# Softmax's division moved behind the output projection, and the low parts of rotated keys and queries moved to GpSimd

## The chip, the cores and the metric

The kernel runs on one core of a Trainium2 chip. The metric is the device time of one execution in microseconds; a version's time is the median of several executions. The engines are named as the profile names them: PE is TensorE (PEld its weight loads), DVE is VectorE, ACT is ScalarE, POOL is GpSimd, and SP issues most transfers.

## The reference

One layer on 1024 tokens of 256 features: half a mixture-of-experts block, attention, and half a mixture-of-experts block again, each on the layer-normed x and added to x. The change lies in the attention. It has 16 heads. A score is a gated mix of two products, a plain one (64 features) and one of rotated queries and keys (128 features):

```python
qs = (x @ wq_sem).reshape(b, sl, H, DS)
ksem = (x @ wk_sem).reshape(b, sl, H, DS)
qg = _rope((x @ wq_geo).reshape(b, sl, H, DG))
kg = _rope((x @ wk_geo).reshape(b, sl, H, DG))
v = (x @ wv).reshape(b, sl, H, DV)
scores = g * sem_scores + (1.0 - g) * geo_scores
scores = jnp.where(causal[None, None], scores, NEG_INF)
attn = jax.nn.softmax(scores, axis=-1)
out = jnp.einsum('bhqk,bkhd->bqhd', attn, v).reshape(b, sl, H * DV)
return out @ wo
```

## The kernel before

**Phases.** A first expert phase, the attention phase (from about 126 us), and a second expert phase (from about 670 us). Attention is written by hand: each engine has its own program, and semaphores tie them together. Nothing is scheduled by a planner; an engine does its instructions in the order in which they are written.

**Groups and steps.** The 16 heads go in 8 groups of two (`hh` 0 and 1); the first and the last group are written out, six run in a loop of three turns with two groups each (`par` 1 and 0, the halves of double buffers). In a group each head goes through 8 tiles of 128 queries; step (hh, i) is tile i. Tile i has i + 1 key tiles, since it is causal.

**A tile's way.** TensorE makes the scores in PSUM (tile `S`), two steps ahead. VectorE adds the mask and takes the row minimum of the negative (`lows`, L1359). ScalarE takes the exponential and its row sum (`exps`, L1231, row sum in `total`). VectorE takes 1 / total (`inverse`, L1365, four columns in turn). GpSimd multiplies the row of probabilities by it (`normalize`, L1184). TensorE transposes it in batches of up to four blocks (L1500) into one of two PSUM banks `TR`. Since every float32 product is made of three products of rounded parts, ScalarE copies a batch rounded into the high part of `pt` (`round_transposed`, L1240), and VectorE subtracts that for the low part (`rest_transposed`, L1370); only then is the `TR` bank free for the next batch but one. After tiles 3 and 7 TensorE multiplies by the values (task PV), ScalarE and VectorE split that too (L1290, L1409), and TensorE projects it with wo (task W, two chunks of two query tiles each), which VectorE adds to x (`project_add`, L1377).

**Tasks beside the steps.** The table `BESIDE` gives for each step two lists of tasks, one ahead of the transposes, one behind. X projects the rotated features of the next group; S the plain ones; V the values; G, of each half of 512 tokens, makes the two parts of the rotated features: ScalarE rounds (L1276) and VectorE subtracts (L1399), each twice. In between lies the rotation itself, six instructions of GpSimd (`rope_ops`, L1097 to L1109; `ROPE_OPS` tells at which steps). SP then moves the parts into the key and query tile `qk` (`move_geo`, eight transfers a half), and ScalarE's next X that writes the same buffer (`at_rot`) waits for these. GpSimd also makes the low parts of the weights (`split`, L1177), behind ScalarE's rounding (L1296). In the prologue (`PRO`) rotation and G of the first half are VectorE's alone; those of the second half use `probs` as a buffer.

All engines wait in the order of their own program: what stands behind a waiting instruction waits with it.

Of the kernel before, what the change touches and what calls it, by code (L numbers as in the profile page):

```python
# [7 lines left out]
ALU = mybir.AluOpType  # L8
# [6 lines left out]
X = mybir.AxisListType.X  # L15

P = 128
N, D = 1024, 256
NT, KD = N // P, D // P
# [18 lines left out]
QT = 4  # L38
# [8 lines left out]
def wait_apart(engine, sem, value, passed):  # L47

    engine.wait_ge(sem, value)
    if not isinstance(value, int):  # L50
        engine.sem_inc(passed, 1)
# [210 lines left out]
def ffn_phase(nc, name, kept, x, xh, xl, consts, w_ffn, w_router, bias, xn_dram, y_dram, x_in, x_out, consts_in=None, start=None):  # L262
# [613 lines left out]
    (1, 3): ([("S", 1, 0)], []),  # L876
    (1, 4): ([("S", 1, 1)], []),
    (1, 5): ([("W", 1, 1), ("G", 1)], [("PV", 2)]),
    (1, 6): ([], []),
    (1, 7): ([("W", 2, 0)], [("W", 2, 1)]),  # L880
}

ROPE_OPS = {(0, 1): (0, 0, 4), (0, 2): (0, 4, 6), (1, 1): (1, 0, 2), (1, 2): (1, 2, 4), (1, 3): (1, 4, 6)}


# [96 lines left out]
def attention_phase(nc, name, ffn_sems, start, x, consts, w_qk, w_v, w_o):  # L982

    with ExitStack() as ctx:
# [21 lines left out]
        total = a.sb("total", [P, 4])  # L1006
        inv = a.sb("inv", [P, 4])

        passed_pool = a.sem("passed_pool")
        passed_act = a.sem("passed_act")  # L1010
# [12 lines left out]
        rope_step = a.sem("rope_step")  # L1023
        geo_hi = a.sem("geo_hi")
        geo_lo = a.sem("geo_lo")
        geo_moved = [a.sem(f"geo_moved{half}") for half in range(2)]
# [3 lines left out]
        inv_ready = a.sem("inv_ready")  # L1030
        probs_ready = a.sem("probs_ready")
        tr_ready = a.sem("tr_ready")
# [7 lines left out]
        def tile_of(g, hh, i):  # L1040
            return 2 * NT * g + NT * hh + i
# [4 lines left out]
        def probs_of(i, n):  # L1046
            at, _ = P_SLOT[i]
            return probs[:, at:at + n]

        def scores_of(i, n):  # L1050
# [75 lines left out]
        def _(sp):  # L1126
# [9 lines left out]
            def move_geo(g, par, half):  # L1136

                cols = slice(half * HALF, (half + 1) * HALF)
                turned, _, _ = rope_buffers(2 * g + half)
                for which in range(2):  # L1140
                    sp.wait_ge(geo_lo, 2 * (2 * g + half) + which + 1)
                    for block_ in range(4):
                        is_k, hh = divmod(block_, 2)
                        to = HALF_G * which + (DS if hh == 0 else 0)
                        sp.dma_start(qk[to:to + HALF_G, par, is_k, hh, :, cols].bitcast(F32),
                                     turned[HALF_G * block_:HALF_G * (block_ + 1), 2 * which:2 * which + 2, :])\
                          .then_inc(geo_moved[half], 16)
# [26 lines left out]
        def _(pool):  # L1174
# [3 lines left out]

            def normalize(tile):
                g, hh, i = tile  # L1180
                T = tile_of(g, hh, i)
                wait_apart(pool, inv_ready, T + 1, passed_pool)
                row = probs_of(i, (i + 1) * P)
                pool.tensor_scalar(row, row, inv[:, i % 4:i % 4 + 1], 1.0, ALU.mult, ALU.mult)\  # L1184
                    .then_inc(probs_ready, 1)

            pool.sem_clear(ffn_sems)
            for part in (LO, HI):
                for G in range(2):
                    at = pt_col(G, QT * G + 3, 2)  # L1190
                    pool.memset(pt[:, part, at:at + P].bitcast(F32), 0.0).then_inc(pt_zero, 1)
            rope_ops(pool, 1, 1, 0, 6)
            split(wqk_hi, wqk_lo, 2, wqk[:, LO, :], raw_qk[:], wqk[:, HI, :])
            for i in range(2):
                normalize((0, 0, i))

            def group(g, par, first, last):
                for hh in range(2):
                    for i in range(NT):
                        tile = ahead(hh, i, g, last)  # L1200
                        if tile is not None:
                            normalize(tile)
                        if not last and (hh, i) in ROPE_OPS:
                            half, start, stop = ROPE_OPS[hh, i]
                            rope_ops(pool, 2 * g + 2 + half, half, start, stop)
                        if (hh, i) == O_SPLIT:
                            split(wo_hi, wo_lo, g + 1, wo[:, LO, :], raw_vo[:], wo[:, HI, :])
                        if (hh, i) == W_SPLIT and not last:
                            split(wqk_hi, wqk_lo, g + 3, wqk[:, LO, :], raw_qk[:], wqk[:, HI, :])
                            split(wv_hi, wv_lo, g + 2, wv[:, LO, :], raw_vo[:], wv[:, HI, :])  # L1210

# [142 lines left out]
        def _(dve):  # L1354
# [6 lines left out]

            def inverse(tile):
                g, hh, i = tile
                dve.wait_ge(exp_done, tile_of(g, hh, i) + 1)
                dve.reciprocal(inv[:, i % 4:i % 4 + 1], total[:, i % 4:i % 4 + 1]).then_inc(inv_ready, 1)  # L1365

# [6 lines left out]

            def project_add(m, bank, G, c):
                dve.wait_ge(m_ready, m + 1)
                at = x[:, QT * G + 2 * c:QT * G + 2 * c + 2, :].rearrange("p t d -> p (t d)")
                dve.tensor_tensor(at, M[:, bank, :], at, ALU.add).then_inc(m_read, 1)  # L1377

            def task(t, g, par, m, n_hi, bank):
                proj = M[:, bank, :] if bank is not None else None  # L1380
                if t[0] == "S":
# [11 lines left out]
                    op.then_inc(m_read, 1)  # L1393
                if t[0] == "G":
                    r = 2 * g + t[1]
                    turned, _, _ = rope_buffers(r)
                    for which in range(2):
                        dve.wait_ge(geo_hi, 2 * r + which + 1)
                        dve.tensor_tensor(turned[:, 2 * which, :], turned[:, 2 * which, :], turned[:, 2 * which + 1, :],  # L1399
                                          ALU.subtract).then_inc(geo_lo, 1)  # L1400
                if t[0] == "V":
# [9 lines left out]
                if t[0] == "W":  # L1411
                    project_add(m, bank, t[1] % 2, t[2])

# [10 lines left out]
            for i in range(2):  # L1424
                inverse((0, 0, i))

            def group(g, par, first, last):
                def beside(tasks):
                    for t in tasks:
                        if absent(t, first, last) or t[0] == "X":  # L1430
                            continue
                        nxt = t[0] in "SG"
                        m = chunk_index(g, t, first, last) if t[0] == "W" else None
                        n_hi = split_index(g, t, first, last) if t[0] in ("V", "S") else None
                        bank = None if t[0] == "G" else bank_of(t, first, last)
                        task(t, g + 1 if nxt else g, 1 - par if nxt else par, m, n_hi, bank)

                for hh in range(2):
                    for i in range(NT):
                        tile = ahead(hh, i, g, last)  # L1440
                        for part in range(4):
                            if tile is not None and LOWS_AT[hh, i] == part:
                                lows(tile)
                            if tile is not None and INVERSE_AT[hh, i] == part:
                                inverse(tile)
                            if part == 1:
# [13 lines left out]
            for c in range(2):  # L1460
                project_add(m_end + c, (END_BANK + 1 + c) % 2, 1, c)

        @block.tensor
        def _(pe):
# [27 lines left out]
            def transposes(g, hh, i):  # L1492
                pe.wait_ge(probs_ready, tile_of(g, hh, i) + 1)
                row = probs_of(i, (i + 1) * P)
# [202 lines left out]
```

## Time and profile before

| | us |
|---|---|
| median of 3 runs | 790.46 |
| lowest, highest | 788.62, 793.78 |
| the profiled execution | 788.66 |
| its span (first to last instruction) | 786.9 |
| mean granted TensorE clock | 0.917 of full speed |

The profile is of one execution. Times in it count from the span's start. An instruction's line is that of the kernel before; in the changed kernel lines are up to 17 smaller or 6 larger. The granted clock is 1.00 at 2.4 GHz and 0.50 at 1.2 GHz; between them it is a mean over a stretch.

### The profile page before, as it was taken

Reading aid. Unit: us, or ns where it says so; the run is one execution under the profiler, and the core shown is the slowest. Engines: PE = TensorE matmul, PEld = TensorE weight load, DVE = VectorE, ACT = ScalarE, POOL = GpSimd, SP = SyncE. Lnnn points to the kernel's source line nnn. Section 1 sums busy time; section 2 is a strip of 40 time slices with the busy share of each in tenths; the row PEclk is TensorE's granted clock in tenths of the full one; section 3 lists DMA queues with packets and bytes.
Section 4 is the critical chain, followed back from the end, with each engine's and each line's share of the span. In section 5 each row is a group of like instructions: output and inputs, shape, how many; then the busy total and the mean of one; then the engine's idle time right before and its main releaser. Section 6 shows DMA issues by size and latency. Waiting matters only on the chain. (4 is left out here: it accounts for less than half of the span.)

```text
span 786.9 us, 13103 instructions
## 1 busy us (share of the span) xinstructions
PE 667.7 (85%) x3792; PEld 582.2 (74%) x3792; DVE 516.8 (66%) x1251; ACT 395.5 (50%) x880; POOL 349.0 (44%) x355
## 2 busy tenths in 40 slices
PE   4799936599799799969979978997997998779990
PEld 4688824488698698869869866986986897668870
DVE  6734385776966857856785783769568676773344
ACT  4244322575656647626564662656556464335430
POOL 1276171563651843626276171636618121037425
PEclk9789976699999899979999997999999999679996
DMA  8756431520302112031130203203021100845734
GB/s 302 288 140 152 104 101 47 134 54 14 95 6 62 45 51 68 1 97 28 40 77 18 67 14 83 54 14 94 0 68 32 37 0 1 296 153 161 137 107 140
DMA packets 37260, 66.56 MB, mean 85 GB/s; under 512 B 5904, under 2 KB 18064, under 8 KB 37072
## 3 DMA queue, kind: packets, MB, share of 16 engines
q1 hardware_dynamic: 32688, 53.42, 22.8%
q0 software_dynamic: 4512, 12.33, 7.4%
q8 instruction: 39, 0.64, 0.4%
q14 instruction: 21, 0.17, 0.1%
HBM read 37.68 MB, written 11.27 MB: 62 GB/s over the span
## 5 line engine op out<-in xcount | busy, mean ns | idle before, releaser
L1184 POOL TENSOR_SCALAR at_probs<-at_probs,at_inv 128x128 f32<-128x128 f32 (+7 forms) x128 | 95.6, 747 | 263.9 <-DVE at_inv L1365 263.8
L1231 ACT ACTIVATE at_probs<-at_S,at_low 128x128 f32<-128x128 f32 (+7 forms) x128 | 95.0, 742 | 59.0 <-DVE at_low L1359 58.7
L1500 PE MATMUL at_TR<-all_consts,at_probs 128*128 128x128 f32 x576 | 91.9, 291 | 36.2 <-DVE at_pt L1370 32.4
L1370 DVE TENSOR_TENSOR at_pt<-at_TR,at_pt 128x512 fp32r<-128x512 f32 (+1 forms) x192 | 100.9, 551 | 19.6 <-ACT at_pt L1240 17.7
L1359 DVE CUSTOM_DVE_ANT_0 at_S<-at_S,st_mask 128x128 f32<-128x128 f32 (+7 forms) x128 | 96.8, 756 | 15.1 <-PE at_S L1469 12.7
L1500 PEld LDWEIGHTS at_TR<-all_consts,at_probs 128*128 128x128 f32 x576 | 72.2, 150 | 46.4 <-DVE at_pt L1370 32.1
L1240 ACT ACTIVATE at_pt<-at_TR 128x512 fp32r<-128x512 f32 (+1 forms) x192 | 87.3, 488 | 35.0 <-PE at_TR L1500 34.5
L447 POOL DMA_INDIRECT f_rows<-xn_dram,f_sources x62 | 59.5, 960 | 82.9 <-DVE f_sources L630 56.9
L1467 PE MATMUL at_S<-at_qk 128*128 128x512 f32 (+1 forms) x192 | 74.5, 388 | 6.6 <-issue 6.5
L1467 PE MATMUL at_M<-at_pt,at_v 128*128 128x512 f32 x192 | 67.8, 353 | 0.9 <-DVE at_pt L1370 0.9
L1468 PE MATMUL at_S<-at_qk 128*128 128x512 f32 (+1 forms) x192 | 68.2, 355 | 0.0
L1469 PE MATMUL at_S<-at_qk 128*128 128x512 f32 (+1 forms) x192 | 68.2, 355 | 0.0
L803 PE MATMUL f_bank<-f_w_routed,f_xt 128*128 x248 | 66.1, 390 | 0.7 <-ACT f_xt L502 0.7
L1469 PE MATMUL at_M<-at_pt,at_v 128*128 128x512 f32 x192 | 66.5, 346 | 0.0
L1468 PE MATMUL at_M<-at_pt,at_v 128*128 128x512 f32 x192 | 66.4, 346 | 0.0
L1467 PE MATMUL at_M<-all_xh,st_wqk 128*128 128x512 f32 x128 | 55.9, 437 | 10.2 <-DVE at_qk L1391 6.8
L657 DVE TENSOR_TENSOR f_b_hid<-f_bank,f_b_silu 128x128 f32<-128x128 f32 x62 | 18.1, 291 | 62.0 <-ACT f_b_silu L508 62.0
L1468 PE MATMUL at_M<-all_xl,st_wqk 128*128 128x512 f32 x128 | 53.6, 419 | 0.0
L1469 PE MATMUL at_M<-all_xh,st_wqk 128*128 128x512 f32 x128 | 53.1, 415 | 0.0
L464 POOL DMA_INDIRECT f_rows<-y_dram,f_slots x32 | 31.2, 976 | 45.3 <-DMA y_dram<-f_rows 36.2
L1409 DVE TENSOR_TENSOR at_ot<-at_M,at_ot 128x512 fp32r<-128x512 f32 x31 | 21.1, 681 | 45.5 <-ACT at_ot L1290 45.5
L803 PEld LDWEIGHTS f_bank<-f_w_routed,f_xt 128*128 128x128 f32 x248 | 43.8, 196 | 4.9 <-issue 1.3
(190 smaller groups left out, 1730.1 us busy)
## 6 DMA issues: line engine op xcount, KB each, us to landing
at_qk<-at_rot SPq DMA_DIRECT2D x120, 128.0 KB, 2.4
f_w_routed<-in_w_ffn SPq DMA_DIRECT2D x16, 768.0 KB, 11.3
y_dram<-f_rows SPq DMA_DIRECT2D x30, 256.0 KB, 2.6
st_raw_qk<-in_w_qk SPq DMA_DIRECT2D x9, 512.0 KB, 4.1
xn_dram<-f_rows SPq DMA_DIRECT2D x4, 512.0 KB, 8.4
st_raw_vo<-in_w_v SPq DMA_DIRECT2D x8, 256.0 KB, 2.7
st_raw_vo<-in_w_o SPq DMA_DIRECT2D x8, 256.0 KB, 3.3
f_w_raw<-in_w_ffn SPq DMA_DIRECT2D x4, 384.0 KB, 5.0
```

The costliest lines, as they stand in the source:

```text
L447: pool.indirect_dma_start(out=rows[:, j % SLOTS, :], out_offset=None, in_=xn_dram[:], in_offset=bass.IndirectOffsetOnAxis(ap=sources[:, j: ...
L464: pool.indirect_dma_start(out=rows[:, TOPK * t + k, :], out_offset=None, in_=y_dram[:], in_offset=bass.IndirectOffsetOnAxis(ap=slots[:, k, ...
L803: last = pe.matmul(bank[:, 2 + j % 2, 0:2 * F], xt[:, j % 2, k * P:(k + 1) * P], w_routed[:, bass.ds(w_of[j] + 2 * k * F, 2 * F)], start=( ...
L1184: pool.tensor_scalar(row, row, inv[:, i % 4:i % 4 + 1], 1.0, ALU.mult, ALU.mult)\
L1231: act.activation(probs_of(i, n), scores_of(i, n), ACT.Exp, bias=low[:, i % 4:i % 4 + 1], scale=-1.0, accum_out=total[:, i % 4:i % 4 + 1]). ...
L1240: act.activation(pt_cells(HI, i // QT, kt0, n, i % QT), TR[:, (BATCH[i] + c) % 2, 0:n, :], ACT.Copy)\
L1359: dve.tensor_tensor_reduce(scores_of(i, n), scores_of(i, n), mask[:, N - n:N], 1.0, 3.0e38, ALU.add, ALU.min, low[:, i % 4:i % 4 + 1]).the ...
L1370: dve.tensor_tensor(pt_cells(LO, i // QT, kt0, n, i % QT), TR[:, (BATCH[i] + c) % 2, 0:n, :], pt_cells(HI, i // QT, kt0, n, i % QT).bitcas ...
L1467: pe.matmul(out, left[0], right[0], start=start, stop=False)
L1468: pe.matmul(out, left[0], right[1], start=False, stop=False)
L1469: return pe.matmul(out, left[1], right[0], start=False, stop=stop)
L1500: last = pe.transpose(TR[:, (BATCH[i] + c) % 2, k, :], row[:, (kt0 + k) * P:(kt0 + k + 1) * P], ident[:])
```

## The change

Five things change, all of them in attention:

1. The probabilities stay undivided. TensorE's transposes wait for the exponential itself (`exp_done`), and GpSimd's 128 multiplications go.
2. The reciprocals are kept for all 16 tiles of a group, in two sets. `project_add` becomes a multiply-and-add for each of its two query tiles: 128x256, product from PSUM, times the reciprocal's column, plus x. It has a further wait, for VectorE's own reciprocals.
3. The low parts of G are GpSimd's (`rope_lows`); the very first half stays with VectorE.
4. GpSimd's program loses its steps: for each group it is rotation, wo split, low parts of half 0, rotation, low parts of half 1, and the two other splits.
5. G 1 moves from the front of step (1,5) to the back part of (1,4); of it only ScalarE's rounding is left beside the steps.

The core of the diff:

```diff
     (1, 3): ([("S", 1, 0)], []),
-    (1, 4): ([("S", 1, 1)], []),
-    (1, 5): ([("W", 1, 1), ("G", 1)], [("PV", 2)]),
+    (1, 4): ([("S", 1, 1)], [("G", 1)]),
+    (1, 5): ([("W", 1, 1)], [("PV", 2)]),
...
-        inv = a.sb("inv", [P, 4])
+        inv = a.sb("inv", [P, 2, 2, NT])
...
                 for which in range(2):
-                    sp.wait_ge(geo_lo, 2 * (2 * g + half) + which + 1)
+                    if isinstance(g, int) and g == 0 and half == 0:
+                        sp.wait_ge(first_geo_lo, which + 1)
+                    else:
+                        sp.wait_ge(geo_lo, 2 * (2 * g + half - 1) + which + 1)
...
-            def normalize(tile):
-                g, hh, i = tile
-                T = tile_of(g, hh, i)
-                wait_apart(pool, inv_ready, T + 1, passed_pool)
-                row = probs_of(i, (i + 1) * P)
-                pool.tensor_scalar(row, row, inv[:, i % 4:i % 4 + 1], 1.0, ALU.mult, ALU.mult)\
-                    .then_inc(probs_ready, 1)
+            def rope_lows(r):
+                turned, _, _ = rope_buffers(r)
+                for which in range(2):
+                    pool.wait_ge(geo_hi, 2 * r + which + 1)
+                    pool.tensor_tensor(turned[:, 2 * which, :], turned[:, 2 * which, :], turned[:, 2 * which + 1, :],
+                                       ALU.subtract).then_inc(geo_lo, 1)
...
             rope_ops(pool, 1, 1, 0, 6)
+            rope_lows(1)
             split(wqk_hi, wqk_lo, 2, wqk[:, LO, :], raw_qk[:], wqk[:, HI, :])
-            for i in range(2):
-                normalize((0, 0, i))
...
             def group(g, par, first, last):
...
+                if not last:
+                    rope_ops(pool, 2 * g + 2, 0, 0, 6)
+                split(wo_hi, wo_lo, g + 1, wo[:, LO, :], raw_vo[:], wo[:, HI, :])
+                if not last:
+                    rope_lows(2 * g + 2)
+                    rope_ops(pool, 2 * g + 3, 1, 0, 6)
+                    rope_lows(2 * g + 3)
+                    split(wqk_hi, wqk_lo, g + 3, wqk[:, LO, :], raw_qk[:], wqk[:, HI, :])
+                    split(wv_hi, wv_lo, g + 2, wv[:, LO, :], raw_vo[:], wv[:, HI, :])
...
-            def project_add(m, bank, G, c):
+            def project_add(m, bank, g, par, hh, G, c):
+                i = QT * G + 2 * c
+                wait_apart(dve, inv_ready, tile_of(g, hh, i + 1) + 1, passed_dve)
                 dve.wait_ge(m_ready, m + 1)
-                at = x[:, QT * G + 2 * c:QT * G + 2 * c + 2, :].rearrange("p t d -> p (t d)")
-                dve.tensor_tensor(at, M[:, bank, :], at, ALU.add).then_inc(m_read, 1)
+                for j in range(2):
+                    at = x[:, i + j, :]
+                    op = dve.scalar_tensor_tensor(at, M[:, bank, j * D:(j + 1) * D], inv_of(par, hh, i + j, 1), at,
+                                                  ALU.mult, ALU.add)
+                op.then_inc(m_read, 1)
...
             def transposes(g, hh, i):
-                pe.wait_ge(probs_ready, tile_of(g, hh, i) + 1)
+                pe.wait_ge(exp_done, tile_of(g, hh, i) + 1)
```

VectorE in step (1,5) of a group in the loop. Before: the add of task W, the two low parts of G 1, the low parts of the transposed tile 5 in two batches, and a reciprocal (REGISTER_ALU and ISA rows set registers for the waits):

```order
L1377 TENSOR_TENSOR all_x<-at_M,all_x 128x512 [waits at_m_ready]
L1398 ISA
L1399 TENSOR_TENSOR at_rot<-at_rot 128x512 [waits at_geo_hi]
L1398 REGISTER_ALU
L1399 TENSOR_TENSOR at_rot<-at_rot 128x512 [waits at_geo_hi]
L1369 REGISTER_ALU
L1370 TENSOR_TENSOR at_pt<-at_TR,at_pt 128x4x128 [waits at_pt_hi]
L1369 REGISTER_ALU
L1370 TENSOR_TENSOR at_pt<-at_TR,at_pt 128x2x128 [waits at_pt_hi]
L1365 RECIPROCAL at_inv<-at_total 128x1 [waits at_exp_done]
```

Now:

```order
L1376 SCALAR_TENSOR_TENSOR all_x<-at_M,at_inv,all_x 128x256 [waits at_m_ready]
L1376 SCALAR_TENSOR_TENSOR all_x<-at_M,at_inv,all_x 128x256
L1365 REGISTER_ALU
L1366 TENSOR_TENSOR at_pt<-at_TR,at_pt 128x4x128 [waits at_pt_hi]
L1365 REGISTER_ALU
L1366 TENSOR_TENSOR at_pt<-at_TR,at_pt 128x2x128 [waits at_pt_hi]
L1361 RECIPROCAL at_inv<-at_total 128x1 [waits at_exp_done]
```

The two instructions on `at_rot` are gone, and the add has become two.

ScalarE at the end of step (1,4) and the start of (1,5). Before, the exponential of tile 6, the two weight splits, the roundings of G 1, and the rounding of the transposed tile 5:

```order
L1231 ACTIVATE at_probs,at_total<-at_S,at_low 128x896 [waits at_tr_ready,at_low_ready]
L1293 ISA
L1296 ACTIVATE st_wqk<-st_raw_qk 128x1024 [waits at_m_ready,st_qk_loaded]
L1293 REGISTER_ALU
L1296 ACTIVATE st_wv<-st_raw_vo 128x512 [waits st_v_loaded]
L1275 ISA
L1276 ACTIVATE at_rot<-at_rot 128x512 [waits at_rope_step]
L1275 REGISTER_ALU
L1276 ACTIVATE at_rot<-at_rot 128x512 [waits at_rope_step]
L1237 REGISTER_ALU
L1240 ACTIVATE at_pt<-at_TR 128x4x128 [waits at_tr_ready]
```

Now, from the last rounding of the step's own transposes on:

```order
L1236 ACTIVATE at_pt<-at_TR 128x128 [waits at_tr_ready]
L1271 ISA
L1272 ACTIVATE at_rot<-at_rot 128x512 [waits at_rope_step]
L1271 REGISTER_ALU
L1272 ACTIVATE at_rot<-at_rot 128x512 [waits at_rope_step]
L1219 REGISTER_ALU
L1227 ACTIVATE at_probs,at_total<-at_S,at_low 128x896 [waits at_tr_ready,at_low_ready]
L1289 ISA
L1292 ACTIVATE st_wqk<-st_raw_qk 128x1024 [waits at_m_ready,st_qk_loaded]
L1289 REGISTER_ALU
L1292 ACTIVATE st_wv<-st_raw_vo 128x512 [waits st_v_loaded]
```

The roundings of G 1 stand ahead of the exponential and of the splits instead of behind them.

GpSimd at the first rotation of a group in the loop. Before, the rotation's six instructions with the multiplications of tiles 4 and 5 between them:

```order
L1097 TENSOR_TENSOR at_rot<-at_rot,st_cs 128x512 [waits at_x_read]
L1099 TENSOR_TENSOR at_x2s<-at_x,st_cs 128x512
L49 REGISTER_ALU
L1184 TENSOR_SCALAR at_probs<-at_probs,at_inv 128x640 [waits at_inv_ready]
L1101 ISA
L1102 TENSOR_TENSOR at_rot<-at_rot,at_x2s 128x512 [waits at_rope_step]
L1104 TENSOR_TENSOR at_rot<-at_rot,st_cs 128x512
L49 REGISTER_ALU
L1184 TENSOR_SCALAR at_probs<-at_probs,at_inv 128x768 [waits at_inv_ready]
L1106 TENSOR_TENSOR at_x<-at_x,st_cs 128x512
L1108 REGISTER_ALU
L1109 TENSOR_TENSOR at_rot<-at_rot,at_x 128x512 [waits at_rope_step]
```

Now, the rotation, the wo split and the two low parts:

```order
L1096 TENSOR_TENSOR at_rot<-at_rot,st_cs 128x512 [waits at_x_read]
L1098 TENSOR_TENSOR at_x2s<-at_x,st_cs 128x512
L1100 ISA
L1101 TENSOR_TENSOR at_rot<-at_rot,at_x2s 128x512 [waits at_rope_step]
L1103 TENSOR_TENSOR at_rot<-at_rot,st_cs 128x512
L1105 TENSOR_TENSOR at_x<-at_x,st_cs 128x512
L1107 REGISTER_ALU
L1108 TENSOR_TENSOR at_rot<-at_rot,at_x 128x512 [waits at_rope_step]
L1178 REGISTER_ALU
L1179 TENSOR_TENSOR at_wo<-st_raw_vo,at_wo 128x512 [waits at_wo_hi]
L1184 REGISTER_ALU
L1185 TENSOR_TENSOR at_rot<-at_rot 128x512 [waits at_geo_hi] x2
```

The multiplications are gone, the rotation runs through, and the low parts follow the wo split in the queue.

## Rows read from the trace of the kernel before

**Rows 1.** The page, busy us (share of the span) and instructions
```profile
PE 667.7 (85%) x3792; PEld 582.2 (74%) x3792; DVE 516.8 (66%) x1251; ACT 395.5 (50%) x880; POOL 349.0 (44%) x355
```

**Rows 2.** Waits of TensorE, 150 to 671 us: us in total, times, longest
```profile
PE at_TR L1500 <- DVE at_pt L1370: 32.4, 17, 3.7
...
PE at_TR L1500 <- POOL at_probs L1184: 3.5, 1, 3.5
```

**Rows 3.** Timeline of DVE, second group: start, us, instruction
```profile
266.62 0.69 DVE L1377 TENSOR_TENSOR all_x<-at_M,all_x 128x512 f32<-128x512 f32 x1
...
267.23 4.35 DVE L1399 TENSOR_TENSOR at_rot<-at_rot 128x512 f32<-128x512 f32 x2
...
271.50 1.01 DVE L1370 TENSOR_TENSOR at_pt<-at_TR,at_pt 128x512 fp32r<-128x512 f32 x2
```

**Rows 4.** Timeline of PE, same place: in brackets idle before
```profile
272.23 1.76 PE L1500 MATMUL at_TR<-all_consts,at_probs 128*128 128x128 f32 x7 [3.70 <-DVE at_pt L1370]
```

**Rows 5.** Timeline of POOL, second group
```profile
266.98 2.38 POOL L1177 TENSOR_TENSOR st_wqk<-st_raw_qk,st_wqk 128x1024 fp32r<-128x1024 f32 x1
```

**Rows 6.** Three lines: count, ns min/median/max, first and last start
```profile
L1399 DVE TENSOR_TENSOR at_rot<-at_rot x30: 676/1744/2698, 137.7 to 605.4; 128x512 f32<-128x512 f32 x30
L1109 POOL TENSOR_TENSOR at_rot<-at_rot,at_x x14: 1276/1282/1295, 167.7 to 600.2; 128x512 f32<-128x512 f32 x14
L690 DVE SCALAR_TENSOR_TENSOR all_x<-f_rows,f_cw,all_x x16: 472/482/486, 102.3 to 783.7; 128x256 f32<-128x256 f32 x16
```

**Rows 7.** Windows, seven stretches: us, busy us by engine, PEclk, DMA, GB/s
```profile
204.62:212.03 7.41, 2.86 (x26) 2.71 (x25) 6.56 (x14) 2.21 (x8) 3.82 (x4) 1.00 0.61 138
268.53:277.27 8.74, 5.04 (x26) 5.04 (x25) 7.18 (x14) 2.58 (x8) 3.99 (x4) 0.65 0.59 135
334.07:342.80 8.73, 5.03 (x24) 5.04 (x25) 7.17 (x14) 2.57 (x8) 3.98 (x4) 0.61 0.63 147
403.67:411.63 7.96, 4.26 (x25) 4.26 (x25) 7.03 (x14) 2.27 (x8) 3.99 (x4) 0.79 0.59 133
468.16:476.23 8.07, 4.38 (x24) 4.12 (x25) 7.14 (x14) 2.30 (x8) 3.97 (x4) 0.79 0.66 136
539.17:547.51 8.34, 4.13 (x25) 3.84 (x25) 7.14 (x14) 2.57 (x8) 3.97 (x4) 0.80 0.62 144
604.03:612.41 8.38, 4.16 (x25) 3.87 (x25) 7.18 (x14) 2.58 (x8) 4.01 (x4) 0.80 0.62 143
```

**Rows 8.** Windows, the like stretch of the last group
```profile
656.23:659.25 3.02, 2.57 (x21) 2.35 (x22) 2.63 (x6) 1.73 (x4) 1.12 (x1) 1.00 0.00 0
```

**Rows 9.** Timeline of ACT, second group
```profile
265.84 1.14 ACT L1276 ACTIVATE at_rot<-at_rot 128x512 fp32r<-128x512 f32 x2
...
268.71 0.61 ACT L1290 ACTIVATE at_ot<-at_M 128x512 fp32r<-128x512 f32 x1
```

**Rows 10.** Timeline of DVE and PE, first group
```profile
208.42 0.67 DVE L1409 TENSOR_TENSOR at_ot<-at_M,at_ot 128x512 fp32r<-128x512 f32 x1
...
211.20 1.07 PE L1500 MATMUL at_TR<-all_consts,at_probs 128*128 128x128 f32 x8 [0.93 <-DVE at_pt L1370]
```

**Rows 11.** Transfers of the rotated half 0, second group: SP, ACT
```profile
234.19 6.03 SPq L1145 DMA_DIRECT2D at_qk<-at_rot  x8
...
242.18 0.69 ACT L1255 ACTIVATE at_rot<-at_M,st_s_geo 128x512 f32<-128x512 f32 x1 [1.37 <-DMA at_qk<-at_rot]
```

**Rows 12.** First tile, timeline of ACT and PE
```profile
152.07 0.19 ACT L1231 ACTIVATION_READ_ACCUMULATOR at_probs<-at_S,at_low 128x1 f32 x1
...
152.99 0.48 PE L1500 MATMUL at_TR<-all_consts,at_probs 128*128 128x128 f32 x1 [3.51 <-POOL at_probs L1184]
```

**Rows 13.** Line L1391, and POOL's timeline where its first one runs
```profile
L1391 DVE SCALAR_TENSOR_TENSOR at_qk<-at_M,st_s_sem,at_qk x32: 734/750/759, 141.1 to 585.6; 64x512 fp32r<-64x512 f32 x32
...
140.56 1.71 POOL L1104 TENSOR_TENSOR at_probs<-at_probs,st_cs 128x512 f32<-128x512 f32 x1
```

More of the change, by code:

```diff
@@ L1024, in attention_phase @@
         geo_hi = a.sem("geo_hi")
+        first_geo_lo = a.sem("first_geo_lo")
         geo_lo = a.sem("geo_lo")
@@ L1030, in attention_phase @@
         inv_ready = a.sem("inv_ready")
-        probs_ready = a.sem("probs_ready")
         tr_ready = a.sem("tr_ready")
@@ L1048, in probs_of, with inv_of @@
             return probs[:, at:at + n]
+        def inv_of(par, hh, i, n):
+            return inv[:, par, hh, i:i + n]
         def scores_of(i, n):
@@ L1192, in _ @@
             rope_ops(pool, 1, 1, 0, 6)
+            rope_lows(1)
             split(wqk_hi, wqk_lo, 2, wqk[:, LO, :], raw_qk[:], wqk[:, HI, :])
-            for i in range(2):
-                normalize((0, 0, i))
             def group(g, par, first, last):
[L1198 to L1210, printed above, removed]
+                if not last:
[7 more added lines that the diff above has]
+                    split(wv_hi, wv_lo, g + 2, wv[:, LO, :], raw_vo[:], wv[:, HI, :])
             group(0, 0, True, False)
@@ L1360, in lows, with inverse @@
                                          ALU.add, ALU.min, low[:, i % 4:i % 4 + 1]).then_inc(low_ready, 1)
-            def inverse(tile):
+            def inverse(tile, par):
                 g, hh, i = tile
                 dve.wait_ge(exp_done, tile_of(g, hh, i) + 1)
-                dve.reciprocal(inv[:, i % 4:i % 4 + 1], total[:, i % 4:i % 4 + 1]).then_inc(inv_ready, 1)
+                dve.reciprocal(inv_of(par, hh, i, 1), total[:, i % 4:i % 4 + 1]).then_inc(inv_ready, 1)
             def rest_transposed(g, hh, i):
@@ L1393, in task @@
                     op.then_inc(m_read, 1)
-                if t[0] == "G":
-                    r = 2 * g + t[1]
-                    turned, _, _ = rope_buffers(r)
+                if t == ("G", 0):
+                    turned, _, _ = rope_buffers(0)
                     for which in range(2):
-                        dve.wait_ge(geo_hi, 2 * r + which + 1)
+                        dve.wait_ge(geo_hi, which + 1)
                         dve.tensor_tensor(turned[:, 2 * which, :], turned[:, 2 * which, :], turned[:, 2 * which + 1, :],
-                                          ALU.subtract).then_inc(geo_lo, 1)
+                                          ALU.subtract).then_inc(first_geo_lo, 1)
                 if t[0] == "V":
@@ L1411, in task @@
                 if t[0] == "W":
-                    project_add(m, bank, t[1] % 2, t[2])
+                    own = (g - 1, 1 - par) if t[1] < 0 else (g, par)
+                    project_add(m, bank, *own, (t[1] % 4) // 2, t[1] % 2, t[2])
             for t in PRO:
@@ L1424, in _ @@
             for i in range(2):
-                inverse((0, 0, i))
+                inverse((0, 0, i), 0)
             def group(g, par, first, last):
@@ L1429, in beside @@
                     for t in tasks:
-                        if absent(t, first, last) or t[0] == "X":
+                        if absent(t, first, last) or t[0] in "XG":
                             continue
-                        nxt = t[0] in "SG"
+                        nxt = t[0] == "S"
                         m = chunk_index(g, t, first, last) if t[0] == "W" else None
                         n_hi = split_index(g, t, first, last) if t[0] in ("V", "S") else None
-                        bank = None if t[0] == "G" else bank_of(t, first, last)
-                        task(t, g + 1 if nxt else g, 1 - par if nxt else par, m, n_hi, bank)
+                        task(t, g + 1 if nxt else g, 1 - par if nxt else par, m, n_hi, bank_of(t, first, last))
                 for hh in range(2):
@@ L1444, in group @@
                             if tile is not None and INVERSE_AT[hh, i] == part:
-                                inverse(tile)
+                                inverse(tile, 1 - par if hh == 1 and i + 2 >= NT else par)
                             if part == 1:
@@ L1460, in _ @@
             for c in range(2):
-                project_add(m_end + c, (END_BANK + 1 + c) % 2, 1, c)
+                project_add(m_end + c, (END_BANK + 1 + c) % 2, GROUPS - 1, 1, 1, 1, c)
         @block.tensor
```

2 lines of the change are left out of this document (removed).

## The prediction

> **What bounds the kernel now.** I read the page's busy times first, then the waits of TensorE inside attention, then the timelines around the longest of them. TensorE is busy 85% of the span [rows 1], so only two things can give time back: its idle time, and time in which it runs at the lower of its two clock levels. In attention (150 to 671 us) one wait stands out: the transposes of the probabilities wait 32.4 us in 17 pieces, the longest 3.7 us, for VectorE's L1370, which empties the transposes' PSUM banks [rows 2]. Their wait for GpSimd's softmax division comes to 3.5 us, and that is one single wait [rows 2], at the first tile. So the division, which the change's name puts first, is hardly on the path today; what matters is who holds VectorE up.
>
> The timeline of the second group shows that. In step (1,5) of a group VectorE adds a projected head (L1377 at 266.62), then makes the low parts of the rotated half 1 (task G 1, two L1399, 267.23 to 271.58), and only then does L1370 for the transposes of query tile 5 (271.50) [rows 3]. TensorE had no more to do at 268.53 and stands until 272.23: 3.70 us [rows 4]. The pair of L1399 takes 4.35 us because GpSimd splits weights beside it (L1177 from 266.98, 2.38 us) [rows 5]; alone one takes 0.68, in the median 1.74, at most 2.70 us [rows 6].
>
> The stall costs more than itself. I cut out the stretch from the moment when TensorE runs dry to the first matmul after the transposes of tile 7, in each of the seven groups that have a task G 1 [rows 7]. The work in it is the same each time. The first stretch keeps the full clock of 2.4 GHz (granted 1.00) and takes 7.41 us; the other six are granted 0.61 to 0.80, so part of each runs at the 1.2 GHz level after the standstill, and take 7.96 to 8.74 us. Together: 7.41 + 8.74 + 8.73 + 7.96 + 8.07 + 8.34 + 8.38 = 57.63 us. The last group has no next group to prepare and no G 1; its like stretch, with somewhat less work, takes 3.02 us [rows 8].
>
> **The change part by part.**
> *G leaves VectorE.* Of 32 L1399 (30 on at_rot [rows 6], two on the prologue's buffer) 30 go to GpSimd. In step (0,4) nothing is gained, as TensorE doesn't wait there. In step (1,5) L1370 can run as soon as L1377 is done and ScalarE has rounded. With the add at 0.96 us instead of 0.69 (below) it ends at 267.6; the first half of the L1370 pair (1.01 us for two [rows 3]) is then done by 268.1, ahead of 268.53, and the 3.70 us go. ScalarE's two roundings of G 1 (1.14 us at 265.84 [rows 9]) move ahead of an exponential and two weight splits; these same instructions stand there in another order, so the rounding behind them keeps its time, and the exponential is 1.1 us later, well ahead of its transposes at 268.5.
>
> *What is late next.* Behind L1370 VectorE needs ScalarE's rounding of the third PV product, L1290, which runs from 268.71 to 269.32 [rows 9]. From the instruction that waits for it (L1409) on, the rest of the stretch is a chain: L1409, the minimum of the next group's first tile, its exponential, roundings, L1370, the transposes of tile 7. The first group shows this chain at full clock: from L1409 at 208.42 to the stretch's end at 212.03 is 3.61 us, with a wait of 0.93 us ahead of the transposes [rows 7, 10]. So a stretch after the change: 269.33 - 268.53 + 3.61 = 4.4 us, and 7 x 4.4 = 30.8. That leaves a wait of about 1.4 us before the transposes of tile 7, where there were 3.7 and up to 0.9. I take it that the clock stays up: the first group had waits of 3.6 and 0.9 us and kept it. **Term: 57.6 - 30.8 = 26.8 us less.** Bounds: 3.4 us a stretch if the chain turns out covered as in the last group ([rows 8], plus 0.4 for the next group's scores), 33.8 less; or the lower clock in six of them still, when 2.86 us of matmul work (the first of [rows 7]) doubles: 6 x 2.9 = 17 given back, 10 less.
>
> *GpSimd's new work.* It loses 128 multiplications and gets 30 L1399 at 1.28 us ([rows 6], L1109 has the same shape). The low parts of half 0 start when ScalarE has rounded, as now, and end later (2 x 1.28 us instead of a pair on VectorE); SP has issued the first four transfers (6.03 us for eight [rows 11]) only after the second is done, so the eight transfers move by about 0.4 us, the first instruction's difference. ScalarE already waits for them in some groups, 1.37 us in the second [rows 11], and what stands behind it has some tenths of slack before TensorE; I take 0, at most 7 x 0.4 = 3 us. Half 1 is done about 4 us earlier than now, since ScalarE rounds in step (1,4) and GpSimd's rotation is long done. The two weight splits stay behind it in GpSimd's queue and wait for ScalarE as now. SP's order is unchanged.
>
> The Trainium skill speaks against such a move: its page GPSIMD Engine Reference, section Performance versus the Vector engine, puts GpSimd at about half VectorE's speed on two-input elementwise work. The trace agrees, 1.28 against 0.68 us [rows 6]. If GpSimd's end were on the path, 30 x 0.6 = 18 us of the gain would be lost; it is not, as TensorE doesn't wait for these low parts but for the VectorE queue behind them.
>
> *The add.* 64 L1377 become 128 multiply-and-adds of 128x256. The nearest row is L690, same form and size from SBUF: 0.48 us [rows 6], so 0.96 for 0.69: +0.27 us, at least 0. Eight a group make 2 us of VectorE, covered by its waits for ScalarE and by the 3 to 4 us that G frees; also the PSUM bank is given back 0.3 us later, ahead of its next writer in every place I followed. It is on the path only at the very end: **+0.3 us.** Its new wait is for reciprocals that VectorE itself made many steps before: 0.
>
> *The division's way.* Transposes wait for the exponential alone. Only the first tile gains: its exponential is done at 152.26, TensorE starts at 152.99 [rows 12]: **0.7 us less.** Elsewhere nothing waited for it: 0. If a wait for ScalarE took its place, it would be no later than the one for GpSimd is.
>
> **Sum:** -26.8 + 0.3 - 0.7 = -27.2 us. The profiled execution took 788.66 us (span 786.9), 1.8 below the median of the three runs, 790.46. So 761.5 beside it and 763 as a median.
>
> **The rivals.**
> *Stall passed on.* The 1.4 us wait at tile 7 grows, or the clock falls there in spite of it. For: six of seven stretches lost it. Against: the first did not, with more idle time. With 17 us given back: 780; with one us a stretch more or half the clock loss: 771. I take 774.
> *More gained.* ScalarE reaches L1290 and the exponential early enough, as it has less to wait for; stretches of 3.4 us: 756.
> *Slower: the add blocked by GpSimd.* The new add reads PSUM, and from SBUF both x and the reciprocal's column. GpSimd now rotates without a pause, beside the adds in steps (0,2), (0,3), (0,7), and splits weights beside that of (1,5): five adds a group. If each of their halves waited out about 1.1 us of a GpSimd instruction, as an L1399 does in the median (1.74 - 0.68), an add would cost 2.1 us more and seven groups 75 us; with half of that uncovered, the time is 763 + 37 = 800. It decides from 27.2 / 35 = 0.8 us uncovered an add. Against it: L1391 has exactly these operands (PSUM, an SBUF column, SBUF), and all 32 take 0.734 to 0.759 us, the first of them, at 141.1, beside GpSimd's L1104 [rows 13]. The Trainium skill's page SBUF — State Buffer, section Who interferes with whom, says that a VectorE instruction with two SBUF inputs contends with a GpSimd one that reads SBUF; by that rule, if the column counted as an input, this rival would hold. The rows of L1391 say that it doesn't count, so the rival gets little.
> *The change doesn't move the wait:* L1370 is late for another reason, such as ScalarE's queue, which has the same work as before; then only 0.7 us: 790.
>
> **How the numbers follow.** Forecast 763: 0.62. Stall passed on, 774: 0.16. More gained, 756: 0.12. No change: 0.05. Slower: 0.05. Runs of this kernel spread by 5 us, so 1% (8 us) is about what a measurement can tell. Faster by over 1% hold the first three: 0.90; within 1% 0.05; slower 0.05. The range reaches from 752 (756 less half the spread, and 1 us for short waits that a freer VectorE may lose) to 779 (774 plus the transfers' 3 us and half the spread); the last two cases and some of the ends stay out.
>
> **What would show it.** Right: no wait over 1 us before the transposes of tile 6, one of 0.5 to 1.5 us before those of tile 7, granted clock 1.00 through steps (1,5) to (1,7), seven stretches of 4 to 5 us; adds of 0.4 to 0.5 us a half, beside GpSimd as apart from it; GpSimd busy under 300 us instead of 349.0 [rows 1]; the first transposes at 152.3. Wrong: L1370 still late in step (1,5), adds of over 1 us a half, ScalarE waiting several us for at_rot's transfers, or a granted clock that still falls in each group. The short waits ahead of tile 5's transposes and those at the loop's start should stay.

## The result and the profile after

The changed kernel takes 764.72 us in the median of four runs (762.47 to 766.86), the kernel before 789.80: a ratio of 0.9674, 95% interval 0.9629 to 0.9718. Run again beside the kernel before on another chip it gave 0.9696 (0.9647 to 0.9745). Ratios here and below leave out runs that lie over 1.5% above the fastest of their kernel, medians and ranges don't; of "loops written out" that leaves two of four.

The page after, its row of busy times, answers to [rows 1]:

```profile
PE 658.0 (86%) x3792; PEld 570.4 (75%) x3792; DVE 486.1 (64%) x1285; ACT 395.0 (52%) x880; POOL 289.8 (38%) x257
```

GpSimd lost 59 us and VectorE 31 us of work. TensorE's ten busy microseconds are no work saved: it ran less of the time at the lower clock (granted 0.933 of full speed in the mean, 0.917 before). Waits of TensorE after, from 145 to 645 us (total, times, longest), against [rows 2]:

```profile
PE at_TR L1500 <- DVE at_pt L1366: 11.9, 15, 1.1
PE at_S L1467 <- issue: 8.9, 2, 4.8
PE at_TR L1500 <- ACT at_probs L1227: 3.0, 1, 3.0
PE at_M L1467 <- DVE at_ot L1409: 2.8, 8, 0.4
```

The wait for VectorE's low parts of `pt` fell from 32.4 to 11.9 us, the longest piece from 3.7 to 1.1. The windows of [rows 7], now:

```profile
199.29:203.63 4.34, 2.92 (x24) 2.53 (x23) 2.94 (x10) 2.16 (x8) 1.58 (x2) 1.00 0.94 233
260.15:264.61 4.46, 3.08 (x26) 2.64 (x25) 3.08 (x11) 2.27 (x8) 1.63 (x2) 1.00 0.93 227
321.17:325.63 4.46, 3.08 (x26) 2.64 (x25) 3.08 (x11) 2.27 (x8) 1.63 (x2) 1.00 0.89 209
388.54:393.01 4.47, 3.09 (x26) 2.65 (x25) 3.09 (x11) 2.27 (x8) 1.65 (x2) 1.00 0.91 231
449.57:454.03 4.46, 3.08 (x24) 2.63 (x25) 3.08 (x11) 2.26 (x8) 1.64 (x2) 1.00 0.85 209
517.78:522.23 4.45, 3.08 (x25) 2.63 (x25) 3.07 (x11) 2.25 (x8) 1.64 (x2) 1.00 0.89 222
578.86:583.30 4.44, 3.06 (x24) 2.61 (x25) 3.06 (x11) 2.24 (x8) 1.62 (x2) 1.00 0.84 206
```

They add up to 31.1 us instead of 57.6, and the granted clock is 1.00 in all. VectorE's timeline in the second group, against [rows 3]:

```profile
258.52 0.87 DVE L1376 SCALAR_TENSOR_TENSOR all_x<-at_M,at_inv,all_x 128x256 f32<-128x256 f32 x2
259.31 1.01 DVE L1366 TENSOR_TENSOR at_pt<-at_TR,at_pt 128x512 fp32r<-128x512 f32 x2
...
260.93 0.69 DVE L1409 TENSOR_TENSOR at_ot<-at_M,at_ot 128x512 fp32r<-128x512 f32 x1 [0.32 <-ACT at_ot L1286]
```

The low parts of `pt` now follow the add directly. TensorE beside it, against [rows 4], and at the start of the loop's second turn:

```profile
260.05 0.98 PE L1500 MATMUL at_TR<-all_consts,at_probs 128*128 128x128 f32 x7
...
261.76 0.38 PE L1467 MATMUL at_M<-at_wo,at_ot 128*128 128x256 f32 x1 [0.37 <-DVE at_ot L1409]
...
263.73 1.12 PE L1500 MATMUL at_TR<-all_consts,at_probs 128*128 128x128 f32 x8 [1.01 <-DVE at_pt L1366]
...
330.67 0.44 PE L1467 MATMUL at_S<-at_qk 128*128 128x384 f32 x1 [4.08 <-issue]
```

Tile 6's transposes wait for nothing; 0.37 us and 1.01 us are left ahead of tile 7's. GpSimd there:

```profile
255.66 2.52 POOL L1185 TENSOR_TENSOR at_rot<-at_rot 128x512 f32<-128x512 f32 x2 [11.28 <-ACT at_rot L1272]
258.14 2.40 POOL L1179 TENSOR_TENSOR st_wqk<-st_raw_qk,st_wqk 128x1024 fp32r<-128x1024 f32 x1
```

The add runs in the middle of that weight split and isn't touched by it. By lines, the adds and GpSimd's low parts (count, ns least/median/most):

```profile
L1376 DVE SCALAR_TENSOR_TENSOR all_x<-at_M,at_inv,all_x x128: 462/476/485, 175.8 to 641.1; 128x256 f32<-128x256 f32 x128
...
L1185 POOL TENSOR_TENSOR at_rot<-at_rot x28: 1277/1292/1307, 164.5 to 575.6; 128x512 f32<-128x512 f32 x28
```

**Where the 26.2 us between the two profiled executions (788.66 and 762.47) came from.** Attention, from its first matmul to its last, took 517.1 us instead of 541.8: 26.5 less in the seven stretches, 0.5 less at the first tile, 2.4 more at the start of the loop's turns. The first expert phase was 4.0 us shorter and the last 2.4 us longer; their code is the same.

### The profile page after: what moved, and what is told of

Read it like the earlier page. It is cut to its first block and busy times, and to the rows that moved or that the text cites. A ratio compares the mean times of both kernels' runs of the same rounds, so it can differ in the third digit from the quotient of the medians.

```text
span 760.7 us, 12911 instructions
## 1 busy us (share of the span) xinstructions
PE 658.0 (86%) x3792; PEld 570.4 (75%) x3792; DVE 486.1 (64%) x1285; ACT 395.0 (52%) x880; POOL 289.8 (38%) x257
## 5 line engine op out<-in xcount | busy, mean ns | idle before, releaser
L1500 PE MATMUL at_TR<-all_consts,at_probs 128*128 128x128 f32 x576 | 86.3, 277 | 15.2 <-DVE at_pt L1366 11.9
L1500 PEld LDWEIGHTS at_TR<-all_consts,at_probs 128*128 128x128 f32 x576 | 66.6, 141 | 26.1 <-DVE at_pt L1366 14.8
L1096 POOL TENSOR_TENSOR at_rot<-at_rot,st_cs 128x512 f32<-128x512 f32 x14 | 18.0, 1287 | 169.2 <-ACT at_x L1251 169.2
L1467 PE MATMUL at_S<-at_qk 128*128 128x512 f32 (+1 forms) x192 | 73.3, 382 | 9.1 <-issue 8.9
L1469 PE MATMUL at_S<-at_qk 128*128 128x512 f32 (+1 forms) x192 | 67.4, 351 | 0.0
L1468 PE MATMUL at_S<-at_qk 128*128 128x512 f32 (+1 forms) x192 | 67.3, 351 | 0.0
L1185 POOL TENSOR_TENSOR at_rot<-at_rot 128x512 f32<-128x512 f32 x28 | 35.5, 1292 | 81.8 <-ACT at_rot L1272 81.8
L1376 DVE SCALAR_TENSOR_TENSOR all_x<-at_M,at_inv,all_x 128x256 f32<-128x256 f32 x128 | 55.4, 475 | 2.9 <-PE at_M L1469 2.9
L1409 DVE TENSOR_TENSOR at_ot<-at_M,at_ot 128x512 fp32r<-128x512 f32 x31 | 21.3, 688 | 45.8 <-ACT at_ot L1286 45.8
```

Source lines behind the costliest of these rows:

```text
L1185: pool.tensor_tensor(turned[:, 2 * which, :], turned[:, 2 * which, :], turned[:, 2 * which + 1, :], ALU.subtract).then_inc(geo_lo, 1)
L1376: op = dve.scalar_tensor_tensor(at, M[:, bank, j * D:(j + 1) * D], inv_of(par, hh, i + j, 1), at, ALU.mult, ALU.add)
L1467: pe.matmul(out, left[0], right[0], start=start, stop=False)
L1468: pe.matmul(out, left[0], right[1], start=False, stop=False)
L1469: return pe.matmul(out, left[1], right[0], start=False, stop=stop)
L1500: last = pe.transpose(TR[:, (BATCH[i] + c) % 2, k, :], row[:, (kt0 + k) * P:(kt0 + k + 1) * P], ident[:])
```

## The experiments

Theory A, the prediction's: the gain comes from G 1's two low parts, which a weight split of GpSimd stretches to 4.35 us, leaving VectorE's queue in step (1,5), and from the clock that then stays up. Rival B: the moved division makes it. A second question is why the pair took 4.35 us: the split beside it, or its place in the queue. Attention times are of each profile, from its first matmul to its last; medians are of four runs, ratios to the kernel before on the same chip.

A profile is of one execution, which lies up to 8.0 us below the median (exponential later) or 6.6 us above it (low parts alone). Part of that is the clock at attention's start. From 20 to 40 us into attention the granted clock was 0.81 with TensorE's loop written out and 1.00 with the exponential later. The two programs are the same up to there, yet the transposes of the first tile 7 begin 52.6 and 49.8 us into attention. A difference of up to 3 us between two attention times tells nothing by itself.

| kernel | median us | ratio (95%) | attention us |
|---|---|---|---|
| division alone | 773.80 | 0.9810 (0.9746 to 0.9873) | 526.1 |
| low parts alone | 777.79 | 0.9841 (0.9797 to 0.9885) | 542.3 |
| weight splits later | 765.39 | 0.9700 (0.9660 to 0.9740) | 520.0 |
| half 0 back | 763.35 | 0.9678 (0.9638 to 0.9717) | 515.6 |
| half 1 alone | 760.45 | 0.9650 (0.9613 to 0.9688) | 517.7 |
| exponential later | 752.40 | 0.9569 (0.9524 to 0.9613) | 504.3 |
| loops written out | 748.04 | 0.9421 (0.9342 to 0.9499) | 500.9 |
| the same again | 743.08 | 0.9446 (0.9390 to 0.9503) | 499.4 |
| TensorE's loop written out | 753.87 | 0.9527 (0.9471 to 0.9583) | 504.0 |
| changed kernel again | 763.63 | 0.9696 (0.9647 to 0.9745) | 517.4 |
| three edits together | 736.61 | 0.9379 (0.9324 to 0.9434) | 492.0 |

**Weight splits later.** The kernel before with one edit in GpSimd's program:

```diff
-                        if (hh, i) == W_SPLIT and not last:
+                        if (hh, i) == (1, 5) and not last:
```

> The kernel before with one edit: GpSimd's two weight splits run one step later, behind its division of tile 7, so that they no longer run beside VectorE's pair of low parts of G 1; these stay on VectorE in step (1,5). It tells why the pair cost 4.35 us. If it is contention with the split: the pair takes 1.4 to 2 us, the wait before tile 6's transposes falls from 3.7 to about 1 us, the clock stays up, and the time is 765 to 770. If the pair's place in VectorE's queue is what matters, whatever it runs beside: 784 to 790, with stretches of over 7 us.

Line L1399 in this kernel, and VectorE's timeline in its second group:

```profile
L1399 DVE TENSOR_TENSOR at_rot<-at_rot x30: 678/687/1778, 134.1 to 580.6; 128x512 f32<-128x512 f32 x30
```

```profile
259.37 1.29 DVE L1399 TENSOR_TENSOR at_rot<-at_rot 128x512 f32<-128x512 f32 x2
260.57 1.02 DVE L1370 TENSOR_TENSOR at_pt<-at_TR,at_pt 128x512 fp32r<-128x512 f32 x2
```

The same pair, still at its old place, takes 1.29 us instead of 4.35 [rows 3]. Its stretches, the first two of seven that are alike:

```profile
199.22:203.66 4.44, 2.85 (x25) 2.71 (x25) 3.59 (x12) 2.20 (x8) 3.44 (x3) 1.00 0.78 178
260.68:265.23 4.55, 2.93 (x25) 2.68 (x25) 3.62 (x12) 2.29 (x8) 3.37 (x2) 1.00 0.77 172
```

31.7 us in all seven, the clock at 1.00. So it was the split, not the place, and taking the two apart gives what the whole change gives, as far as the intervals tell.

**Division alone.** The changed kernel with G back on VectorE:

```diff
-    (1, 4): ([("S", 1, 1)], [("G", 1)]),
-    (1, 5): ([("W", 1, 1)], [("PV", 2)]),
+    (1, 4): ([("S", 1, 1)], []),
+    (1, 5): ([("W", 1, 1), ("G", 1)], [("PV", 2)]),
...
-                    rope_lows(2 * g + 2)
...
-                    rope_lows(2 * g + 3)
...
```

> The division's part of the change alone: undivided probabilities, reciprocals kept, the add as a multiply-and-add, GpSimd's program without its steps; but the low parts of the rotated features (G) stay on VectorE, and G 1 stays at the front of step (1,5). Theory A (the gain comes from G 1's two low parts leaving VectorE's queue in step (1,5), and the clock that then stays up): the seven stretches keep most of their 7.4 to 8.7 us, only the first tile's 0.5 us and what an earlier GpSimd split brings are gained: 783, between 776 and 788. Rival B (the gain comes from the division's move, since GpSimd no longer stands between exponential and transposes and no longer contends with VectorE): near the changed kernel's time, 763 to 768.

It fell between the two, 2.2 us under A's range and 5.8 above B's. GpSimd and VectorE in its second group:

```profile
261.84 2.40 POOL L1175 TENSOR_TENSOR st_wqk<-st_raw_qk,st_wqk 128x1024 fp32r<-128x1024 f32 x1 [12.76 <-ACT st_wqk L1278]
264.19 1.72 POOL L1175 TENSOR_TENSOR st_wv<-st_raw_vo,st_wv 128x512 fp32r<-128x512 f32 x1
```

```profile
263.75 2.71 DVE L1386 TENSOR_TENSOR at_rot<-at_rot 128x512 f32<-128x512 f32 x2
```

With no multiplication of tile 6 ahead of it, the first split starts 1.9 us before the pair instead of 0.25 [rows 3, 5], so less of it falls on the pair: 2.71 us. The wait before tile 6's transposes is 2.25 us, the seven stretches take 43.9 us, and the clock falls in two of them instead of six. The second, where it falls, and the third, where it doesn't:

```profile
264.87:271.51 6.64, 4.39 (x24) 4.10 (x25) 5.71 (x14) 2.32 (x8) 1.04 (x1) 0.74 0.72 164
328.00:334.16 6.16, 2.93 (x25) 2.68 (x25) 5.23 (x13) 2.30 (x8) 1.05 (x1) 1.00 0.73 165
```

Of the 15.7 us that attention is shorter than before, 13.7 lie in the stretches. So the division's move gained mainly through the time at which the splits run, not through transposes that waited for it.

**Low parts alone.** The kernel before with both halves' low parts among GpSimd's steps, and the splits a step later:

```diff
...
+                        if (hh, i) in ((0, 4), (1, 4)) and not last:
+                            rope_lows(2 * g + 2 + hh)
-                        if (hh, i) == W_SPLIT and not last:
+                        if (hh, i) == (1, 5) and not last:
...
```

> The other part alone: the low parts of the rotated features go to GpSimd, placed among its steps (half 0 behind tile (0,4), half 1 behind tile (1,4), the weight splits one step later); G's roundings stay at the front of step (1,5), the division stays with GpSimd, and the add stays one instruction. Theory A: the stall before tile 6's transposes goes and the clock stays at 1.00 in the seven stretches; only the first tile's 0.5 us is missing: 766, between 762 and 771. Rival B: 787 to 791.

The seven stretches did as A says: 31.4 us, clock 1.00. But 777.79 is above its range; the time went somewhere else. ScalarE's timeline in step (0,6) of the second group, and its waits and TensorE's for it in attention:

```profile
240.36 0.69 ACT L1269 ACTIVATE at_rot<-at_M,st_s_geo 128x512 f32<-128x512 f32 x1 [4.21 <-DMA at_qk<-at_rot]
```

```profile
ACT at_rot L1269 <- DMA at_qk<-at_rot: 29.0, 7, 4.2
```

```profile
PE at_M L1479 <- ACT at_rot L1269: 11.3, 7, 1.6
```

The low parts of half 0 stand behind the multiplication of tile 6, so the transfers that read them go late, ScalarE's next write of `at_rot` waits for them in every group, and the tiles 6 and 7 of head 0 take 6.2 to 7.0 us instead of 3.9: 18.3 us more in seven groups. Most of what is left is the clock behind it. In four of the seven groups the granted clock in the 10 us from the start of tile 7's transposes is 0.83 or 0.84, and the way from there to tile 7 of head 1 takes 29.1 to 29.3 us; in the other three the clock is 1.00 and the way takes 27.3 to 27.6.

**Half 1 alone.** The same with `(hh, i) == (1, 4)`, and half 0's low parts on VectorE.

> The kernel before with half 1's low parts alone on GpSimd, behind its division of tile (1,6), and the two weight splits one step later; half 0's low parts stay on VectorE in step (0,4), and the division stays where it was. Theory A: what the run with both halves on GpSimd and the division unmoved lost, it lost through half 0's transfers, which came later by two GpSimd instructions and a division ahead of them: here ScalarE's wait for at_rot in step (0,6) of a group is back to a few us in total, tiles 6 to 7 of head 0 are back to 3.9 us, and the time is 766, between 762 and 770. If it lost through GpSimd's longer queue as such: 772 or more.

ScalarE's wait is gone:

```profile
ACT at_rot L1269 <- DMA at_qk<-at_rot: 1.0, 1, 1.0
```

Attention takes 24.1 us less than before, without the division's move. So the loss of the run above came with half 0's low parts, and B is out: the division's move isn't needed for the gain.

**Half 0 back.**

```diff
...
                 if not last:
-                    rope_lows(2 * g + 2)
                     rope_ops(pool, 2 * g + 3, 1, 0, 6)
...
```

> The changed kernel with the low parts of half 0 back on VectorE in step (0,4), as before; those of half 1 stay with GpSimd. Theory A says that only half 1's place in step (1,5) mattered: 764, within 3 us of the changed kernel. If GpSimd's later low parts of half 0, and so the later transfers of at_rot, cost time, this is up to 3 us faster than the changed kernel; if the pair on VectorE costs in step (0,4) as it did in step (1,5), it is 10 to 25 us slower.

No difference that the runs tell: 0.9678 against 0.9674. Within the intervals, some 3 us, half 0's place is free in the changed kernel, where GpSimd's queue is short.

**Exponential later.** The changed kernel with two table entries, for step (1,6):

```diff
-EXPS_AT = dict(zip(STEPS, [3, 1, 1, 3, 2, 2, 2, 2,  1, 3, 3, 2, 3, 2, 0, 3]))
-INVERSE_AT = dict(zip(STEPS, [3, 1, 3, 3, 2, 2, 3, 2,  1, 2, 3, 2, 3, 2, 1, 2]))
+EXPS_AT = dict(zip(STEPS, [3, 1, 1, 3, 2, 2, 2, 2,  1, 3, 3, 2, 3, 2, 2, 3]))
+INVERSE_AT = dict(zip(STEPS, [3, 1, 3, 3, 2, 2, 3, 2,  1, 2, 3, 2, 3, 2, 2, 2]))
```

> The changed kernel with one thing moved in step (1,6): the exponential of the next group's first tile and its reciprocal stand behind the roundings of the transposed tile 6 instead of ahead of them. The wait before tile 7's transposes, 1.0 us in each of seven groups, goes through ScalarE doing that exponential first. Theory A: the waits go, the stretches fall from 4.4 to 3.4 to 3.6 us, as the last group's, and nothing else becomes late: 757, between 754 and 760. Rival: the next group's first transposes then wait for that exponential as long as tile 7's did: 763 to 768.

The stretches, two of seven (22.5 us in all):

```profile
196.33:199.51 3.18, 2.85 (x25) 2.53 (x23) 2.63 (x10) 2.16 (x8) 1.58 (x2) 1.00 0.90 206
256.17:259.38 3.21, 2.84 (x24) 2.62 (x25) 2.76 (x11) 2.23 (x8) 1.65 (x2) 1.00 0.90 204
```

They fell by 1.2 us each, to 3.2; A expected 3.4 to 3.6. The median is 1.6 us below its range, on a chip where the kernel before is 3 us faster. Nothing became late in their place. Of the 12.8 us that attention is shorter in this profile than in the changed kernel's, only 8.6 lie in the stretches; 2.4 lie ahead of the first tile 7, where this profile had the higher clock.

**Loops written out.** All five of the form

```diff
-            with pe.Fori(0, (GROUPS - 2) // 2) as j:
+            for j in range((GROUPS - 2) // 2):
```

> The changed kernel with its loop of three turns written out on all five engines, and nothing else. The waits of TensorE put down to issue at the start of the loop's second and third turn (4.1 and 4.8 us) have no other engine behind them. If they come from the loop's return itself: they go, and the half clock after them too, so 8.9 us and about 4 us less: 752, between 748 and 757. If the engine waits for new instructions of a longer program as well, the same time appears elsewhere: 761 to 768.

> The changed kernel with all five loops written out once more, beside the changed kernel itself on one chip: its attention phase takes 501 us, within 2 us; the first and the last expert phase, whose code is the same in both, give the rest of the difference. So it is 16 us faster than the changed kernel, give or take 6 for the expert phases.

> The changed kernel with TensorE's loop alone written out; the other four engines keep theirs. If the two waits put down to issue are the return of TensorE's own loop: they go, and the attention phase takes 501 us, as with all five loops written out, instead of 517. If they are another engine's loop that TensorE feels through a semaphore: they stay, or turn into a named wait of like length, and the phase takes 510 us or more.

> The changed kernel itself again, for the comparison on one chip: 764 us, within 4; attention 517 us, within 2; the two loop waits of 4 to 5 us each. If the waits put down to issue were a matter of that one profiled run, they would be 6.5 us together, as before the change.

In the changed kernel, run again, the waits without a releaser are there, and longer:

```profile
PE at_S L1467 <- issue: 9.9, 2, 5.1
```

With TensorE's loop alone written out no such wait is left, the granted clock is 1.00 from 160 to 632 us, and attention takes 13.5 us less than in the changed kernel beside it; with all five, 18.0 less. So most of it is the return of TensorE's own loop. The 4.5 us between the two were not taken apart by a run. Of these, 1.4 lie ahead of the first tile 7, before the loop begins; and six short waits of TensorE for VectorE's L1392, 2.1 us together, go only with all five loops written out. By the medians the two kernels are 9.8 and 20.6 us faster than the changed kernel beside them. That is a wider gap, but the last expert phase, whose code is the same, took 120.2 us in the one profile and 114.2 in the other.

**Three edits together:** half 0 back, loops written out, exponential later.

> The changed kernel with three edits at once: half 0's low parts on VectorE again, the loop written out, and the exponential of the next group's first tile behind tile 6's roundings. If each works as its own run is expected to, and they don't touch each other: 764 less 12 less 7 less 1: 744, between 740 and 752. If writing out the loop only moves its waits: 755 to 760.

It is the fastest of all: 736.61 us, where the kernel before takes 786.80 on the same chip; a ratio of 0.9379 against the change's own 0.9674. It came out 7 us below the 744 expected and 3 below the range. The loops, put down with 12 us, gave 20.6 beside the changed kernel (743.08 against 763.63), and on this chip the kernel before is 3 us faster than on the first.

## Why the prediction came out as it did

**The stall and the clock: right, in cause and in size.** For the seven stretches the prediction expected 7 x 4.4 = 30.8 us, measured 31.1; the term of 26.8 came to 26.5. The 1.4 us left at tile 7 came as 0.37 + 1.01, the first of them ahead of the projection that waits for L1409, as the chain had it. That the pair was slow because of the split beside it was an argument from two timelines; the run with the splits moved has shown it. What the prediction left out follows from that run: nothing had to leave VectorE, it was enough to keep the two apart in time.

**Stall passed on, more gained:** neither. The wait at tile 7 didn't grow, and it went only when the exponential was moved as well.

**The add.** Priced by L690 at 0.48 us a half, it took 0.476 in the median and 0.485 at most, beside GpSimd as apart from it. The slower rival has nothing for it. At the end it was put at +0.3: TensorE's wait there grew from 5.6 to 5.9 us. Before, waits of TensorE from 123 to 675 us:

```profile
PE f_bank L169 <- DVE f_rows L162: 7.2, 2, 5.6
...
PE at_S L1467 <- issue: 6.5, 2, 3.9
```

After, from 119 to 675 us:

```profile
PE f_bank L169 <- DVE f_rows L162: 7.5, 2, 5.9
```

**The first tile: mis-sized.** 0.7 expected; the wait fell from 3.51 [rows 12] to 2.97 us, so 0.5.

**The waits at the loop's start: wrong.** They "should stay", and grew from 6.5 to 8.9 us. In the seven other profiles that keep TensorE's loop they are 7.8 to 9.9 us, also where only the splits moved (8.6). Why they were shorter in the kernel with the stalls stays open; that they come with TensorE's own loop is shown.

**GpSimd's work and half 0's transfers.** GpSimd came to 289.8 us, under the 300 expected, and its low parts to 1.292 us where VectorE's take 0.68. The Trainium skill's page GPSIMD Engine Reference, section Performance versus the Vector engine, puts GpSimd at about half VectorE's speed on such two-input work; the trace agrees. The transfers cost nothing that the run with half 0 back could tell, as taken. But the bound of 3 us was not safe by itself: it holds where the division's move empties GpSimd's queue ahead of the low parts, and behind a multiplication, in low parts alone, the same low parts cost 18 us.

**The total.** The terms gave 27.2 us, the profiled executions differ by 26.2: 24.7 in attention, where the 2.4 of the loop was missing from the sum, and 1.5 in phases that the change doesn't touch. That the last 1.5 us bring the total nearer to the forecast is chance.

## What to carry to other kernels

When one engine's instruction takes several times its usual time, look at what GpSimd does in the same microseconds, and move either of them by a step before moving work between engines. Price a stall with the clock that it costs behind it. And give an idle time without a releaser its own experiment: here it was a loop, and writing it out gave about half as much in attention as the whole change (13.5 of 24.7 us).

## What the runs showed of the hardware

**Two-input work of VectorE and GpSimd in SBUF takes turns.** In division alone, GpSimd's second split took 1.72 us, against 1.28 and 1.30 in the median in the changed kernel and with the splits later, and VectorE's pair 2.71 instead of 1.29: both lose. The lengths fit each waiting for the other's running instruction to end. In the kernel before, the first split has 2.13 us left when the pair starts, and the longest L1399 takes 2.70 us, about 2 more than alone [rows 3, 5, 6]. The add, which reads PSUM, x and a column of `inv`, kept 0.462 to 0.485 us. The Trainium skill's page SBUF — State Buffer, section Who interferes with whom, calls the pair of ports that the two engines share an exclusive lock; the runs agree for L1399, and show that the column doesn't bring the add under it.

**A loop's return cost TensorE 4.1 to 5.1 us a time in the changed kernel,** and the clock fell behind it. The windows that follow the two waits in the changed kernel:

```profile
330.67:338.00 7.33, 7.33 (x26) 6.02 (x27) 1.69 (x6) 1.64 (x4) 0.00 (x0) 0.77 0.02 6
460.00:467.00 7.00, 7.00 (x23) 5.75 (x24) 1.69 (x6) 1.64 (x4) 0.00 (x0) 0.68 0.02 5
```

TensorE works without a pause in both, and is granted 0.77 and 0.68. The Trainium skill's page Runtime: NRT & Kernel Launch, section Instruction fetch mechanics, says that a taken branch out of the part of the program that is held must fetch its target before the engine goes on. The runs agree as far as they go: no such wait where the loop is written out. The fetch itself no run here shows.
